# Reordering the seam between attention and feed-forward in a decoder layer

## The diff under test

There are four parts. The low half of the last batch's first keys is made at step N+4 instead of N+2, behind the row statistics of that step. From step N on, the tiles' turns stand ahead of the cross attention's weighted values; the outputs of heads 126 and 127 are no longer cut in two; and at step N the first tile's gate stands ahead of them. Each product of the first tile waits for its own piece of weights instead of all eight. The loads of the stored output weights (wvo) are asked for at the head of a step instead of behind the loads of the queries' weights.

```diff
-KEY_STEP = [(2, steps[SB] - 1) for steps in [UNIT_STEP] * (BATCHES - 1) + [LAST_STEP]]
+KEY_STEP = [(steps[0] - 1, steps[SB] - 1) for steps in [UNIT_STEP] * (BATCHES - 1) + [LAST_STEP]]
...
-    for stage in ("xv", 0, 1, "turns", "xs", 2, 3, "ti", "xT", "xp"):
+    for stage in (("xv", 0, 1, "turns", "xs", 2, 3, "ti", "xT", "xp") if n < N else ("turns", "xv", 0, 1, 2, 3, "xs", "ti", "xT", "xp")):
...
                 def step(n):
                     b, l = batch_step(n)
+                    k = n - 1
+                    if HEADS <= k < N:
+                        g = k % 2
+                        filled_by(("o", k - 2, SB - 1))
+                        if k // 2 == PAIRS:
+                            sp.wait_ge(kept_o[g], 32 * PAIRS)
+                        for i in range(2):
+                            sp.dma_start(wvo[i][:, :, SEQ * g:SEQ * g + SEQ].bitcast(F32),
+                                         keep_o[g][i][k // 2 % PAIRS]).then_inc(got_o[g], 16)
                     for c, sh, mm in pieces_in(n):
...
                             load_absorbed(2, m // 2)
-                    k = n - 1
-                    if HEADS <= k < N:
...
-                def times(dst, rows, pieces):
+                def times(dst, rows, pieces, first=False):
                     for k, piece in enumerate(pieces):
+                        if first:
+                            pe.wait_ge(w_lo, piece + 1)
...
-                        pe.wait_ge(w_lo, 8)
                         pe.wait_ge(exp_done, SB * N)
-                    times(ps[:, 0, :], qgT, range(0, 8)).then_inc(f_gate, 1)
+                    times(ps[:, 0, :], qgT, range(0, 8), t == 0).then_inc(f_gate, 1)
...
-                    cross("xv", cross_values)
-                    if out:
-                        outputs(n - 2, (0, 1))
-                    ffn(TURN_U, turn_up_rows)
-                    ffn(TURN_G, turn_gate_rows)
-                    cross("xs", cross_scores)
-                    if out:
-                        outputs(n - 2, (2, 3))
-                    ffn(GATE, gate)
+                    if n < N:
+                        cross("xv", cross_values)
+                        if out:
+                            outputs(n - 2, (0, 1))
+                        ffn(TURN_G, turn_gate_rows)
+                        cross("xs", cross_scores)
+                        if out:
+                            outputs(n - 2, (2, 3))
+                    else:
+                        ffn(TURN_U, turn_up_rows)
+                        ffn(TURN_G, turn_gate_rows)
+                        cross("xv", cross_values)
+                        if n == N:
+                            ffn(GATE, gate)
+                        if out:
+                            outputs(n - 2, range(SB))
+                        cross("xs", cross_scores)
+                        if n > N:
+                            ffn(GATE, gate)
                     ffn(UP, up)
```

More of the change, by code:

```diff
@@ L842, in up @@
                     pe.wait_ge(f_sil, t + 1)
-                    if t == 0:
-                        pe.wait_ge(w_lo, 16)
-                    times(ps[:, 0, :], quT, range(8, 16)).then_inc(f_up, 1)
+                    times(ps[:, 0, :], quT, range(8, 16), t == 0).then_inc(f_up, 1)
                 def down(t):
@@ L850, in down @@
                         pe.wait_ge(f_o, t)
[L851 to L854, removed]
+                    times(ps[:, 1, :], qiT, range(16, 24, 2), t == 0)
+                    times(ps[:, 2, :], qiT, range(17, 24, 2), t == 0).then_inc(f_down, 1)
                 def step(n):
@@ L1417, in cross_late @@
                 def cross_late(c, l):
[L1418 to L1425, removed]
                     u = unit_at(c, l, -1)
@@ L1437, in cross_late @@
                         stats(y[:, c % 2, u, :], st1, mv1, nm1, ve1, x1_stat, x1_mean, x1_var, t)
+                    if l in KEY_STEP[c]:
+                        hf = KEY_STEP[c].index(l)
+                        dve.wait_ge(kb_hi, 2 * c + hf + 1)
+                        for h in range(REP):
+                            rows, cols = slice(XD * h, XD * h + XD), slice(CTX * h, CTX * h + CTX)
+                            last = nc.vector.tensor_tensor(kb[1][rows, :, cols], kc_raw[rows, SB * hf:SB * hf + SB],
+                                                           kb[0][rows, :, cols].bitcast(F32), ALU.subtract)
+                        last.then_inc(kb_lo, 1)
                     u = unit_at(c, l, 4)
```

## What the kernel has to compute

```python
x = layernorm(x + attn(x))          # causal latent attention, 32 heads
x = layernorm(x + xattn(x, ctx))    # 32 heads of 32, 8 key groups, 64 context rows
x = layernorm(x + ffn(x))           # quantized SwiGLU, 1024 -> 512 -> 1024

# ffn: rows rounded to integers, per row, once for gate and once for up
gate = (qg @ w_gate.T) * sg * s_wgate
up = (qu @ w_up.T) * su * s_wup
inter = clip(silu(gate) * up, -10, 10)
out = (qi @ w_down.T) * si * s_wdown  # qi, si: inter rounded in the same way
```

## Baseline

| | before |
|---|---|
| median of 3 runs (lowest to highest) | 2468.5 us (2466.99 to 2469.21) |
| profiled execution, and its span | 2470.88 us, 2468.9 us |
| TensorE (PE) busy | 2407.5 us, 98% |
| VectorE (DVE) busy | 1733.1 us, 70% |
| ScalarE (ACT) busy | 1496.0 us, 61% |
| GpSimd (POOL) busy | 569.5 us, 23% |
| PE in slice 36 of 40 (2160 to 2222 us) | 7 tenths, with 8 or 9 in every other slice |

### Profiler output for the unedited kernel

The page is one execution under the profiler, slowest core; times in us unless marked ns, Lnnn a source line. Parts: engine busy times, 40 slices in busy tenths (PEclk is TensorE's granted clock), DMA queues, the critical chain, the costliest instruction groups (busy, mean ns, idle before and its releaser), DMA issues.

```text
span 2468.9 us, 36955 instructions
## 1 busy us (share of the span) xinstructions
PE 2407.5 (98%) x13080; PEld 2065.3 (84%) x13080; DVE 1733.1 (70%) x3603; ACT 1496.0 (61%) x3213; POOL 569.5 (23%) x476
## 2 busy tenths in 40 slices
PE   8999999999999999999999999999999999979998
PEld 6888888888888888888888888888888888868886
DVE  4566666756787776666777766666777777778786
ACT  5655556665666665655665565655665666646764
POOL 2211101220121222221121131311212111265452
PEclk9999999999999999999999999999999999999999
DMA  8344454444333245434323345236222333432233
GB/s 309 121 165 150 145 165 155 146 144 147 118 103 107 84 136 185 141 101 138 107 84 107 107 158 187 101 116 193 89 98 87 124 124 116 152 118 86 86 112 111
DMA packets 168981, 322.36 MB, mean 131 GB/s; under 512 B 20320, under 2 KB 78432, under 8 KB 166240
## 3 DMA queue, kind: packets, MB, share of 16 engines
q1 hardware_dynamic: 168800, 320.00, 38.6%
HBM read 250.74 MB, written 69.21 MB: 130 GB/s over the span
## 4 chain that ended last, share of the span: by engine, by line
PE 86%; DVE 6%; ACT 4%; issue 1%; DMA 1%; POOL 0%; SPq 0%; DVEq 0%; POOLq 0%
PE ps L739 27%; PE ps L605 10%; PE ps L759 8%; PE ps L622 5%; PE ps L825 5%; PE ps L589 5%; PE ps L713 3%; PE ps L673 3%; PE ps L676 3%; PE ps L675 3%; PE ps L674 3%; PE ps L677 2%; PE ps L799 2%; PE ps L703 2%; PE ps L779 2%
## 5 line engine op out<-in xcount | busy, mean ns | idle before, releaser
L739 PE MATMUL ps<-wvo,outT 128*128 128x512 f32 x3072 | 743.1, 396 | 11.0 <-DVE outT L1234 4.8
L739 PEld LDWEIGHTS ps<-wvo,outT 128*128 128x128 f32 x3072 | 570.0, 189 | 137.3 <-issue 16.9
L1356 DVE TENSOR_TENSOR y<-ps,y 128x512 f32<-128x512 f32 x512 | 334.4, 682 | 110.2 <-PE ps L739 105.6
L960 ACT ACTIVATE prob<-ps,nmax 128x512 f32<-128x512 f32 (+3 forms) x512 | 266.9, 525 | 175.2 <-DVE nmax L1281 166.7
L605 PE MATMUL ps<-cq,wabs 128*128 128x512 f32 x1152 | 292.0, 398 | 2.9 <-DVE outT L1234 1.9
L967 ACT ACTIVATE prob<-prob,rinv 128x512 f32<-128x512 f32 (+3 forms) x512 | 246.1, 552 | 57.4 <-DVE rinv L1533 57.4
L1649 POOL TENSOR_TENSOR r_turn<-r_turn,sin 128x512 f32<-128x512 f32 x64 | 82.3, 1286 | 850.7 <-ACT r_turn L939 850.7
L1281 DVE TENSOR_REDUCE nmax<-ps 128x1 f32<-128x512 f32 (+3 forms) x512 | 251.5, 491 | 17.5
L605 PEld LDWEIGHTS ps<-cq,wabs 128*128 128x128 f32 x1152 | 210.0, 188 | 45.5 <-issue 3.6
L759 PE MATMUL ps<-pT,kv 128*128 128x512 f32 (+1 forms) x1152 | 233.9, 356 | 4.6 <-DVE y L1356 4.6
L759 PEld LDWEIGHTS ps<-pT,kv 128*128 128x128 f32 x1152 | 196.5, 188 | 40.9 <-DVE y L1356 5.3
(11 more groups left out here) (174 smaller groups left out, 4546.6 us busy)
## 6 DMA issues: line engine op xcount, KB each, us to landing
wvo<-keep_o SPq DMA_DIRECT2D x192, 512.0 KB, 5.3
wabs<-keep_q SPq DMA_DIRECT2D x288, 192.0 KB, 2.5
keep_o<-wvo SPq DMA_DIRECT2D x64, 512.0 KB, 5.2
wv_raw<-wvp SPq DMA_DIRECT2D x16, 1152.0 KB, 6.8
keep_q<-wabs SPq DMA_DIRECT2D x96, 192.0 KB, 2.8
pw_raw<-wdm SPq DMA_DIRECT2D x30, 512.0 KB, 3.6
wq_raw<-wqp SPq DMA_DIRECT2D x32, 256.0 KB, 2.6
y<-x SPq DMA_DIRECT2D x4, 2048.0 KB, 11.3
```

The costliest lines, as they stand in the source:

```text
L739: last = nc.tensor.matmul(dst, outT[oi][:, p % 2, hh, P * i:P * i + P], wvo[wi][:, hh, SEQ * g:SEQ * g + SEQ], start=(hh == 0 and c == 0), ...
L960: nc.scalar.activation(prob[:, PCOL[i]:PCOL[i] + P * (i + 1)], ps[:, bk, c0:c0 + P * (i + 1)], ACT.Exp, bias=nmax[:, i:i + 1], accum_out=r ...
L1356: nc.vector.tensor_tensor(dst, full(name), dst, ALU.add).then_inc(drained[bank_of(name)], 1)
```

## A guess before measuring

The prediction took TensorE, busy for 98% of the span, to bound the kernel. Its terms, 8 - 3 + 3 + 3 = 11 us saved, gave 2457.5 us, with 8 chances in 10 between 2450 and 2464 us.

## Measured

About level: a run takes 0.41% less time than it did.

The changed kernel takes 2458.03 us (median of 6 runs, 2457.45 to 2459.39), beside 2468.47 us before. The ratio is 0.9959, with a 95% interval of 0.9947 to 0.9971, or 10.4 us less. The forecast was 2457.5 us.

A forecast was written before the change was run, and what follows sets the result against it.

The forecast's parts named there:

- about 8 us from filling the seam's first holes: Between last attention head and third feed-forward tile: earlier gate and turn fill TensorE's outT wait, y wait goes; about 8 us.
- A second wait, of 2.31 us for the additions of outputs into y: At the seam: an earlier gate frees ScalarE, weight halves and additions come sooner, and TensorE's 2.31 us wait should go.
- 8 - 3 = 5: At the seam: 8 us saved by filling its first holes, less 3 us returned by the moved key split.
- The three that it named there: TensorE's waits at the seam: 4.76 us for outT, 2.31 us for additions into y, 4.45 us for sil.
- 3 us come back from the moved key split: At the seam: the split lands two steps later on a loaded VectorE, the next sil waits behind it; 3 us returned.
- 3 us from the turns: Outside the seam: turns ahead of these products fill about 3 us of TensorE's 4.3 us in eight waits for xpT.
- 3 us from asking for the output weights first: Outside the seam: 3.9 us of TensorE's waits for output weights mostly go when asked for first; about 3 us.
- The way to the other side: Moved key split holds up sil, pulled-ahead work meets later weight waits; all 11 us lost, near 2469 us (within 0.2%: 0.11).

## Afterwards

### Why the total was right and its parts were not

**The main cause.** The change gains 10.4 us, most of it from two kinds of waits of TensorE that lie outside the seam between attention and feed-forward, the place that most of the change is about. Turns of the feed-forward's tiles put ahead of the cross attention's weighted values gave 6.6 us when they were the only change. Of these some 5.3 us are seen in the last 210 us, where that kernel needed 209.8 us and those without the turns 215.0 and 215.2. The rest may lie in the waits for the output weights, which were shorter in its profile than in that of the kernel before; why is open. The output weights asked for first gave 2.6 us alone. The rearranged seam, with the first tile's gate ahead of the outputs and the keys split later, gave 1.2 us alone, with an interval that includes no change.

**Forecast: about 8 us from filling the seam's first holes.** This is the step that failed. The first tile's gate and a turn were to fill a hole of 4.76 us in front of the outputs of head 126, and the products behind it were to keep their pace. They were done early, but the hole opened again behind them, at 3.25 us, and the 24 products behind it took 7.31 instead of about 5.7 us. The hole is a wait for outT, the turned values of a head pair that VectorE makes. The forecast took the moment at which outT is ready as given. It was not: the earlier turn freed the rows that GpSimd overwrites, so GpSimd went on at once, beside the four weight halves (low halves of the feed-forward's weights) that VectorE makes ahead of outT, and these took 7.66 us instead of 4.59. With nothing but GpSimd held back until outT was done, they took 4.61 us, the wait fell to 0.28 us, the products took 5.73 us and the kernel 2452.96 us instead of 2458.03.

A second wait, of 2.31 us for the additions of outputs into y, was to go because the weight halves and the additions would come sooner. It went, but for another reason, which is luck: counted from the scores of the last head, the additions began at 43.54 us instead of 42.85, and the output products had ended before them. The outputs were no longer cut in two, so that the last of them did not need the PSUM bank of the first any more.

From the scores of the last head to the fifth tile's gate the changed kernel needed 103.15 us. The kernel before took 103.87 in its profile, one that differs from it only by the order of the loads 105.55, and one with nothing but the seam rearranged 104.13. By these profiles the seam gained at most 2.4 us, where 8 - 3 = 5 were forecast.

The forecast also put most of the waits that are left into this seam. The three that it named there make 11.5 us, of some 61 us in which TensorE was idle in the profile of before (a span of 2468.9 us, 2407.5 of them busy).

The Trainium skill, page "SBUF — State Buffer", section "Who interferes with whom", says that a VectorE instruction with two SBUF inputs contends with a GpSimd instruction that reads SBUF, and that one with at most one SBUF input, outside VectorE's 2-port modes, does not. Its section "Summary: rules for kernel authors" adds that the second of the two to issue waits until the first has finished. By that rule the weight halves, which read two SBUF tensors, are stretched by GpSimd's products, and reductions with one input are not. The trace agrees: a weight half takes 0.68 us at its shortest and 2.66 at its longest, and the four at the hole take 1.9 us each (7.66 / 4) beside GpSimd; the reduction amax_u (the largest magnitude of a row) takes 1.21 us beside GpSimd too, and outT, with one of its two inputs in PSUM, 0.68 us each.

**Forecast: 3 us come back from the moved key split.** Right in direction and near in size. With the split back in its old place the changed kernel took 2455.56 us, 2.5 us less. Moved, the split took 3.71 us instead of 6.39, but the four weight halves that VectorE then made in its place, beside GpSimd, took 6.71 us instead of 3.45. Instead of one long wait of TensorE (4.44 us for sil, VectorE's product of a tile's gate and up, behind which their PSUM bank is free for the next tile) there are two (2.73 us for sil and 4.53 for x1T, the turned rows of the cross attention), with slow products behind both. The wait right behind the moved split is that for x1T, and not the one for sil that was forecast.

**Forecast: 3 us from the turns.** Right mechanism, too small: the last 210 us of the kernel gave 5.3 us. All eight waits for xpT (the turned probabilities of the cross attention), 4.3 us together, have gone, where 3 us of them were counted, and two waits for av (its weighted values), 0.6 us, have gone with them.

**Forecast: 3 us from asking for the output weights first.** Right mechanism, and near in size: 2.6 us alone. The two profiles compared show 6.2 us there, because the profiled execution of before waited longest: with the old order the last head's scores began at 2150.01, 2145.40 and 2146.80 us in three profiles, with the new order always between 2143.77 and 2144.29.

**The way to the other side,** in which the moved split and later waits for weights eat up the whole gain, came true in part: the split cost 2.5 us, and a wait for x1T grew from 0.58 to 4.53 us. It could not outweigh the turns and the loads, which act outside the seam.

So the sum was right because its errors cancelled, which is luck. Of the 10.4 us, 5.3 for the turns and 2.6 for the loads leave 2.5 us for the seam, half of the 5 forecast; the turns gave 2.3 us more than forecast.

### What to carry to other kernels

When an operation is pulled ahead to fill a hole, ask which engine its end sets free, and what that engine will run beside: an idle GpSimd let loose next to VectorE's two-input operations reopened the hole that was filled, and one more wait on GpSimd was worth 5 us. Loads that are needed soonest belong ahead of a burst in their queue, and a wait on DMA read from one profile is to be compared with the spread of the runs before it is priced. Moving work of a loaded engine to a later step needs a look at what that engine does there: here the moved split made one long wait of TensorE into two and cost 2.5 us.

### What the runs showed of the hardware

A wait of a few microseconds costs TensorE more than itself, and not always the same. Behind the hole of 3.25 us the granted clock was 0.77 of full speed (2171.2 to 2178.5 us), between its two levels of 1.2 and 2.4 GHz, and 24 products took 7.31 us; with the hole at 0.28 us it was 1.00 and they took 5.73. In the kernel with the rearranged seam alone, the same 24 products behind a hole of 3.22 us took 8.61 us. Two kernels that differ only in the loads, long before the seam, needed 103.87 and 105.55 us there: behind the same wait of 2.31 us the products of the first tile's up ran at 0.39 us in one and half of them at 0.63 us in the other. Differences of this size in one stretch of one profile say nothing about a change.

With the output weights asked for first, the times spread less: 2465.08 to 2467.02 us in 11 runs, beside 2465.77 to 2471.36 in 17 runs before. But the old order does not always spread them: with the turns alone moved, 7 runs lay between 2460.89 and 2462.95 us, and with the rearranged seam alone 11 runs between 2463.43 and 2468.88. What sets the waits for these loads from one execution to the next is open.
